# A graph and expert kernel: node numbers in their own PSUM bank, and a tile's own rows added by TensorE

## The chip, the cores and the metric

The kernel runs on one core of a Trainium2 chip. The metric is the device time of one execution in microseconds (us), as the median of several runs. The engines are named as the profile names them: PE is TensorE (PEld its weight loads), DVE is VectorE, ACT is ScalarE, POOL is GpSimd and SP is SyncE.

## What is computed

There are 12,500 nodes with 256 features, and 200,000 edges (src, dst), sorted by dst. A graph layer is followed by a layer of eight experts, of which each token uses the best two:

```python
x = x + relu((segment_sum(ln(x)[src], dst) + ln(x)) @ weight1)      # ln: layer norm
t = ln(x)
p = softmax(t @ router_w.T);  combine = the two largest, scaled to sum 1
out = t
for e in range(8):
    out = out + combine[:, e:e+1] * (gelu(t @ w1[e] + b1[e]) @ w2[e] + b2[e])
x = x + out
```

## The kernel before

**Table.** A first stage normalizes x and stores each row twice as float16, a high part and the low rest, in `table` in DRAM (1 KB a row).

**Gather.** The edges are taken in 49 rounds (`ITERS`) of 8 slots (`SLOTS`), 512 edges a slot, from the highest dst down. For each slot POOL issues four indirect DMAs (L361), each of which fetches 128 rows of `table` into `rows`. Before it fills a slot again it waits for `slot_free`, which PE raises when it has gone on to the next slot.

**Sums.** For a slot, DVE writes a one-hot matrix (`one_hot`, L498) that compares the node number of each column, `node_row` (128 float16 numbers in SBUF), shifted by `tile_base`, with the dst of each edge, `dst_f`. PE multiplies it by the gathered rows into the PSUM bank `sums` (`sum_group`, L764, four products). Where a tile of 128 nodes ends inside a slot, DVE adds high and low parts (`park_tile`, L529), SP stores the tile to `park` in DRAM, and the slot is multiplied again for the next tile. The one-hot of slot u + 1 is written in `walk` of slot u.

**Units.** A pair of tiles (256 nodes) is a unit of the rest of the work. There are 49, and each is spread over the eight slots of one round: after `walk(it, u)` every engine runs `part(m, u)`. PE's part computes expert u's hidden layer (`hidden`, L793, 12 products) and the output of the expert before (`output`, L809, 12 products). Between them stand the small steps of the unit on the graph side, which run one unit ahead of the experts:

- u = 0: DVE adds the tiles' own rows to their sums (`add_self`, L633, two additions of 128x512, for the high and the low part). PE computes the router's `logits` (L840).
- u = 1: PE turns the sums (`transpose_agg`, L821, four transposes into `ps_t`), and ACT copies them back (L972).
- u = 2: PE multiplies them by `weight1` (`graph_product`, L830, into `ps_g`).
- u = 3: DVE reads `ps_g` in `residual` (L641). PE turns the combine weights into `ps_t` (L866).
- u = 4: PE forms the bias sum (L874, into `ps_g`), which DVE adds in `add_bias` (L625) in u = 5.
- u = 7: PE turns the normed tokens into `ps_t` (L852); ACT and DVE split them into `tok_hi` and `tok_lo` (L959, L688), and DVE writes `base` (L693).

So ps_t and ps_g are two of the eight banks of PSUM. `sums` has two, `ps_h` two and `ps_y` two. Each engine's order is that of its own program; semaphores join them. In a round DVE goes from `base` (L693) of u = 7 through the loop's end and start to the one-hot of slot 1, which it writes in `walk` of slot 0. PE has meanwhile the work of u = 0.

SP loads a unit's sums and own rows ahead (`load_sums`), at slot 5 of the round before. The loads wait until the buffers are free.

Of the kernel before, what the change touches and what calls it, by code (L numbers as in the profile page):

```python
# [35 lines left out]
P = 128  # L36
# [21 lines left out]
EPS = 1e-5  # L58
FSCALE = 1024.0
FAR = 1 << 20  # L60
SETUP_STEPS = 13
NEWTON = 3
SQRT_STEPS = 3 + 3 * NEWTON
LN_STEPS = SQRT_STEPS + 1
# [3 lines left out]
def build(nc, x, src, dst, group_max, gw, router_t, w1, b1, w2, b2, out):  # L68
# [7 lines left out]
    with ExitStack() as stack:  # L76
        def sbuf(name, cols, dtype=F32, parts=P):
            return stack.enter_context(nc.sbuf_tensor(name, [parts, cols], dtype))
# [18 lines left out]
        ends = sbuf("ends", MAXES, I32, 1)  # L97
        node_row = sbuf("node_row", P, F16)
        part_col = sbuf("part_col", 1)
        ident = sbuf("ident", P)  # L100
        expert_row = sbuf("expert_row", EXPERTS)
        scratch_act = sbuf("scratch_act", 1)
        ones_col = sbuf("ones_col", 1)
# [38 lines left out]
        ps_h = [psum("ps_h_even"), psum("ps_h_odd")]  # L142
        ps_y = [psum("ps_y_even"), psum("ps_y_odd")]
        ps_t = psum("ps_t")
        ps_g = psum("ps_g")

        x_in = [sem(f"ln_x_loaded_{k}") for k in range(LN_BUFFERS)]
        t_out = [sem(f"table_stored_{k}") for k in range(LN_BUFFERS)]
# [13 lines left out]
        onehot_ready, onehot_free, parked = sem("onehot_ready"), sem("onehot_free"), sem("tile_parked")  # L162
        in_dram = sem("sum_stored")
        x_tile, self_tile, stored = sem("x_tile_loaded"), sem("self_rows_loaded"), sem("tile_stored")
        agg_ready, agg_added, agg_sum, agg_t = sem("agg_loaded"), sem("self_rows_added"), sem("agg_transposed_sum"), sem("agg_transposed")
        gnn_done, front, normed_ready, base_ready = (sem(n) for n in (
            "graph_product_done", "front_vector_step", "tokens_normed", "base_ready"))
        tok_t, tok_hi_ready, tok_lo_ready = sem("tokens_transposed"), sem("token_hi_ready"), sem("token_lo_ready")
# [68 lines left out]
        def _(sp):  # L237
# [44 lines left out]

            def load_sums(m, below):

                lone_wait(agg_added, 2 * m + 2)
                sp.dma_start(by_half(self_rows[:, :]), half_of(table[last_row_pair(below)])).then_inc(self_tile, 16)
                lone_wait(gnn_done, m + 1)
                sp.dma_start(by_half(agg), half_of(park[last_row_pair(below)])).then_inc(agg_ready, 16)
# [85 lines left out]
        def _(v):  # L374
# [80 lines left out]
            v.memset(mv[:, :], 0.0).then_inc(parked, 1)  # L455
            v.memset(comb_a[:, :], 0.0).then_inc(in_dram, 32)
            v.memset(comb_b[:, :], 0.0).then_inc(stored, 16)
            v.memset(scratch[:, :], 0.0).then_inc(agg_added, 2)
            over_batches(v, ln_batch)
            last = LN_BATCHES - 1  # L460
            lone_wait(feat_ready, (last - LN_BUFFERS + 1) * LN_TILES)
# [4 lines left out]


            v.wait_ge(iotas, 5)
            own(v.tensor_scalar(ident[:, :], node_row[:, :], part_col[:, 0:1], None, ALU.is_equal))
            v.wait_ge(consts, 16 * 6)  # L470
            own(v.tensor_copy(group_max_f, group_max_i))
            own(v.tensor_copy(dst_f[:, 0:GROUPS * CHUNKS], dst_i))
# [6 lines left out]
            own(v.tensor_scalar(reaches, group_max_f, tile_start[:, 0:1], None, ALU.is_ge))  # L479
            assert n == SETUP_STEPS  # L480
            v.wait_ge(counted, 1)
            own(v.tensor_copy(reached, ps_g[0:1, :]))
            v.wait_ge(set_up, n)
            own(v.tensor_tensor(ends[:, 0:MAXES - 1], reached[:, 0:MAXES - 1], reached[:, 1:MAXES], ALU.subtract))
            v.wait_ge(set_up, n)
# [7 lines left out]
            def one_hot(group, i):  # L493

                s = v.snap(step, min_val=0, max_val=GROUPS + TILES + 2)
                v.wait_ge(onehot_free, s + 1)
                at = (s & (RING - 1)) * (CHUNKS * P)
                v.scalar_tensor_tensor(  # L498
                    onehot[:, bass.ds(at, CHUNKS * P)].rearrange("p (c n) -> p c n", n=P),
                    node_row[:, :].unsqueeze(1).to_broadcast([P, CHUNKS, P]),  # L500
                    tile_base[:, bass.ds(i, 1)],
                    dst_f[:, bass.ds(group * CHUNKS, CHUNKS)].unsqueeze(2).to_broadcast([P, CHUNKS, P]),
                    ALU.add, ALU.is_equal).then_inc(onehot_ready, 1)
                v.reg_add(step, step, 1)
# [117 lines left out]
            def add_bias(m):  # L622
                v.wait_ge(bias_done, m + 1)
                v.wait_ge(y_added, m * EXPERTS + 8)
                v.tensor_tensor(acc[:, :], acc[:, :], ps_g[:, :], ALU.add).then_inc(bias_added, 1)  # L625

            def add_self(m):

                v.wait_ge(agg_ready, m * 16 + 16)
                v.wait_ge(self_tile, m * 16 + 16)  # L630
                own_rows = self_rows[:, :].rearrange("p (h s d) -> p h s d", h=2, s=2)
                for s in (0, 1):
                    v.tensor_tensor(by_half(agg), by_half(agg), own_rows[:, :, s, :], ALU.add).then_inc(agg_added, 1)  # L633
                    if s == 0:
                        v.wait_ge(agg_added, 2 * m + 3)

            def residual(m):

                v.wait_ge(gnn_done, m + 2)
                v.wait_ge(x_tile, m * 16 + 16)  # L640
                v.scalar_tensor_tensor(x1[:, :], ps_g[:, :], 0.0, x1[:, :],  # L641
                                       ALU.max, ALU.add).then_inc(front, 1)
                v.wait_ge(front, m * FRONT_STEPS + 1)
                for h in (0, 1):
                    ins = v.bn_stats(stats[:, 6 * h:6 * h + 6], x1[:, h * D:(h + 1) * D])
                ins.then_inc(front, 1)
                lone_wait(front, m * FRONT_STEPS + 2)
                for h in (0, 1):
                    ins = v.bn_aggr(mv[:, 2 * h:2 * h + 2], stats[:, 6 * h:6 * h + 6])
                ins.then_inc(front, 1)  # L650
# [12 lines left out]

            def part(m, u, has_front=True):

                if u == 0 and has_front:
                    add_self(m)
                if u == 1:
                    read_logits(m)
                if u == 2:  # L670
                    combine_weights(m)
                if u == 3 and has_front:
                    residual(m)
                if u == 6 and has_front:
                    scale(m, range(9, SQRT_STEPS))
                    normalize(m)
                add_output(m, u)
                if u == 1:
                    top_experts(m)
                if u == 4:  # L680
                    if has_front:
                        scale(m, range(0, 5))
                if u == 5:
                    if has_front:
                        scale(m, range(5, 9))
                if u == EXPERTS - 1 and has_front:
                    v.wait_ge(tok_hi_ready, m + 1)
                    v.tensor_tensor(tok_lo[:, :], ps_t[:, :], tok_hi[:, :].bitcast(F32),  # L688
                                    ALU.subtract).then_inc(tok_lo_ready, 1)
                hid_low(m, u)  # L690
                if u == EXPERTS - 1 and has_front:
                    v.wait_ge(normed_ready, m + 1)
                    v.tensor_tensor(base[:, :], x1[:, :], normed, ALU.add).then_inc(base_ready, 1)  # L693
                if u == 5:
                    add_bias(m)
# [37 lines left out]
        def _(pe):  # L733

            pe.wait_ge(set_up, SETUP_STEPS)
            pe.matmul(ps_g[0:1, :], ones_col[0:TILES, :], reaches[0:TILES, :], start=True, stop=True).then_inc(counted, 1)
            pe.wait_ge(ready, 1)

            for done in (agg_sum, gnn_done):
# [75 lines left out]
            def transpose_agg(m):  # L815

                pe.wait_ge(route, m * ROUTE_STEPS + 1)
                pe.wait_ge(agg_added, 2 * m + 4)
                for k in range(HALVES):
                    for h in (0, 1):  # L820
                        mm = pe.transpose(ps_t[:, k * P2 + h * P:k * P2 + (h + 1) * P],  # L821
                                          agg[:, h * D + k * P:h * D + (k + 1) * P], ident[:, :])
                mm.then_inc(agg_sum, 1)

            def graph_product(m):
                pe.wait_ge(agg_t, m + 1)
                for h in (0, 1):
                    for k in range(HALVES):
                        at = k * P2 + h * P
                        mm = pe.matmul(ps_g[:, h * D:(h + 1) * D], agg[:, at:at + P], gw_sb[:, k * D:(k + 1) * D],  # L830
                                       start=(k == 0), stop=(k == HALVES - 1))
                mm.then_inc(gnn_done, 1)

# [12 lines left out]
            def part(m, u, has_front=True):  # L846

                if u == EXPERTS - 1 and has_front:
                    pe.wait_ge(normed_ready, m + 1)
                    for k in range(HALVES):  # L850
                        for h in (0, 1):
                            mm = pe.transpose(ps_t[:, k * P2 + h * P:k * P2 + (h + 1) * P],  # L852
                                              normed[:, h * D + k * P:h * D + (k + 1) * P], ident[:, :])
                    mm.then_inc(tok_t, 1)
# [6 lines left out]
                if u == 2 and has_front:  # L861
                    graph_product(m)
                if u == 3:
                    pe.wait_ge(route, (m + 1) * ROUTE_STEPS)
                    for h in (0, 1):
                        mm = pe.transpose(ps_t[0:EXPERTS, h * P:(h + 1) * P],  # L866
                                          comb[:, h * EXPERTS:(h + 1) * EXPERTS], ident[:, :])
                    mm.then_inc(comb_td, 1)
                if u == 4:
                    if has_front:  # L870
                        pe.wait_ge(front, m * FRONT_STEPS + 1)
                    pe.wait_ge(comb_tr, m + 1)
                    for h in (0, 1):
                        mm = pe.matmul(ps_g[:, h * D:(h + 1) * D], comb_t[:, h * P:(h + 1) * P], b2_sb[:, :],  # L874
                                       start=True, stop=True)
                    mm.then_inc(bias_done, 1)

# [146 lines left out]
```

## Time and profile before

| | |
|---|---|
| median of 3 runs | 2203.59 us (2200.36 to 2206.17) |
| the profiled execution | 2201.15 us |
| its span, first to last instruction | 2199.3 us |
| PE busy | 1916.7 us, 87% |
| DVE busy | 1580.0 us, 72% |
| POOL busy | 1545.3 us, 70% |
| ACT busy | 723.4 us, 33% |
| mean granted TensorE clock | 0.973 |

The table's stage ends at 107 us and the rounds of gathers fill 109 to 2131 us. What follows is the last units' work. The page's chain of work leads back from the last instruction; "issue" in it is time in which the engine waited for nothing that the profile shows. The page's matmul records are pipelined, so a group's time is read from the starts.

### The profile page before, as it was taken

To read this page: it belongs to the slowest core of one execution; us is meant where nothing else is said; L and a number is where in the kernel's file an instruction comes from. 1 tells how busy PE (TensorE), PEld (TensorE's weight loads), DVE (VectorE), ACT (ScalarE), POOL (GpSimd) and SP (SyncE) were. 2 spreads that over 40 slices of the span, in tenths; PEclk is the share of its full clock that TensorE was granted. 3 is DMA by queue.
4 is the path that set the end of the run, shared out by engine and by line. 5 is a ranking of instruction groups with operands and counts; after the bars stand their busy time and mean duration, and the time that the engine had idled before them with its cause. 6 is when DMAs were issued, how large, how long until landed. Compare 5 with 4: busy or idle time off the path is not lost.

```text
span 2199.3 us, 53689 instructions
## 1 busy us (share of the span) xinstructions
PE 1916.7 (87%) x13064; PEld 1597.6 (73%) x13065; DVE 1580.0 (72%) x4196; ACT 723.4 (33%) x1514; POOL 1545.3 (70%) x1577
## 2 busy tenths in 40 slices
PE   0049999999999999999999999999999899899999
PEld 0018777877777777777787777777777777777778
DVE  9837777777777777777777767767667667666666
ACT  6713232323332332333232332333232333232334
POOL 0077777777777777777777777777777777777750
PEclk9999999999999999999999999999999999999999
DMA  6664454454444444544544444444444444444430
GB/s 251 244 193 139 135 144 139 133 143 136 137 140 137 137 140 136 140 134 133 144 134 134 140 134 133 135 135 132 132 132 129 134 130 131 131 129 127 129 107 16
DMA packets 210243, 304.67 MB, mean 139 GB/s; under 512 B 88376, under 2 KB 155968, under 8 KB 209984
## 3 DMA queue, kind: packets, MB, share of 16 engines
q0 software_dynamic: 75264, 205.62, 33.2%
q1 hardware_dynamic: 118832, 70.63, 11.0%
q10 hardware_dynamic: 15888, 26.22, 3.3%
q14 instruction: 250, 2.05, 0.3%
q8 instruction: 9, 0.15, 0.0%
HBM read 263.27 MB, written 39.06 MB: 137 GB/s over the span
## 4 chain that ended last, share of the span: by engine, by line
POOL 68%; issue 24%; DVE 3%; PE 2%; POOLq 1%; ACT 1%; DMA 1%; DVEq 0%; SPq 0%; ACTq 0%
POOL arena L361 68%; DVE stats L417 1%; POOLq L353 1%; PE ps_y_odd L809 1%; PE ps_h_odd L793 0%; PE ps_h_even L793 0%; ACT arena L921 0%; PE ps_y_even L809 0%; DVE ln_mv L430 0%; DVE ln_work L229 0%; DVE ln_work L228 0%; DVE ln_rstd L230 0%; POOLq L367 0%; DMA feature_table<-arena 0%; DMA arena<-edge_sums 0%
## 5 line engine op out<-in xcount | busy, mean ns | idle before, releaser
L361 POOL DMA_INDIRECT arena<-feature_table,idx x1568 | 1544.4, 985 | 584.9 <-issue 477.5
L764 PE MATMUL sums<-arena,onehot 128*128 128x512 f16 x1960 | 519.5, 396 | 159.2 <-DVE onehot L498 104.4
L498 DVE SCALAR_TENSOR_TENSOR onehot<-node_row,tile_base,dst_f 128x512 f16 x491 | 359.8, 749 | 225.1 <-issue 199.2
L764 PEld LDWEIGHTS sums<-arena,onehot 128*128 x1960 | 185.2, 99 | 356.5 <-issue 228.2
L961 ACT ACTIVATE ps_h_odd<-ps_h_odd,b_sb 128x256 f32<-128x256 f32 x400 | 161.8, 444 | 695.1 <-PE ps_h_odd L793 685.0
L961 ACT ACTIVATE ps_h_even<-ps_h_even,b_sb 128x256 f32<-128x256 f32 x400 | 162.2, 444 | 497.7 <-PE ps_h_even L793 497.7
L601 DVE TENSOR_TENSOR hid_lo<-ps_h_odd,hid_hi 128x512 fp32r<-128x512 f32 x200 | 138.1, 690 | 120.4 <-ACT hid_hi L966 117.9
L793 PE MATMUL ps_h_odd<-tok_hi,w_hi 128*128 128x256 f32 x800 | 201.6, 335 | 0.3 <-issue 0.3
L793 PE MATMUL ps_h_even<-tok_hi,w_hi 128*128 128x256 f32 x800 | 192.6, 322 | 7.8 <-issue 5.8
L793 PEld LDWEIGHTS ps_h_even<-tok_hi,w_hi 128*128 128x128 f32 x800 | 132.8, 191 | 57.8 <-issue 39.8
L793 PE MATMUL ps_h_odd<-tok_lo,w_hi 128*128 128x256 f32 x800 | 169.7, 295 | 0.0
L601 DVE TENSOR_TENSOR hid_lo<-ps_h_even,hid_hi 128x512 fp32r<-128x512 f32 x200 | 136.8, 684 | 44.7 <-ACT hid_hi L966 43.4
L793 PE MATMUL ps_h_odd<-tok_hi,w_lo 128*128 128x256 f32 x800 | 168.9, 294 | 0.0
L793 PEld LDWEIGHTS ps_h_odd<-tok_hi,w_hi 128*128 128x128 f32 x800 | 141.6, 205 | 34.2 <-issue 19.1
L809 PE MATMUL ps_y_even<-w_hi,hid_hi 128*128 128x256 f32 x800 | 164.4, 287 | 0.8 <-DVE hid_lo L601 0.4
L809 PE MATMUL ps_y_odd<-w_hi,hid_hi 128*128 128x256 f32 x804 | 161.5, 282 | 0.8 <-DVE hid_lo L601 0.8
L793 PE MATMUL ps_h_even<-tok_lo,w_hi 128*128 128x256 f32 x800 | 161.7, 284 | 0.0
L793 PE MATMUL ps_h_even<-tok_hi,w_lo 128*128 128x256 f32 x800 | 161.6, 283 | 0.0
L809 PE MATMUL ps_y_even<-w_lo,hid_hi 128*128 128x256 f32 x800 | 161.1, 283 | 0.0
L809 PE MATMUL ps_y_odd<-w_hi,hid_lo 128*128 128x256 f32 x804 | 160.7, 281 | 0.0
L809 PE MATMUL ps_y_odd<-w_lo,hid_hi 128*128 128x256 f32 x804 | 160.5, 281 | 0.0
L809 PE MATMUL ps_y_even<-w_hi,hid_lo 128*128 128x256 f32 x800 | 160.4, 282 | 0.0
(125 smaller groups left out, 3278.2 us busy)
## 6 DMA issues: line engine op xcount, KB each, us to landing
arena<-feature_table,idx POOLq DMA_INDIRECT x1568
out<-acc_out ACTq DMA_DIRECT2D x51, 256.0 KB
arena<-in_x SPq DMA_DIRECT2D x14, 896.0 KB, 5.8
feature_table<-arena ACTq DMA_DIRECT2D x14, 896.0 KB, 3.9
edge_sums<-arena SPq DMA_DIRECT2D x98, 128.0 KB
self_rows<-feature_table SPq DMA_DIRECT2D x49, 256.0 KB
arena<-edge_sums SPq DMA_DIRECT2D x49, 256.0 KB
x<-in_x SPq DMA_DIRECT2D x49, 256.0 KB
```

The source lines that it names most:

```text
L353: pool.sem_inc(pool_passed, 1)
L361: pool.indirect_dma_start(rows[:, c * 2 * D:(c + 1) * 2 * D], None, table, bass.IndirectOffsetOnAxis(ap=idx[:, c:c + 1], axis=0)).then_inc ...
L417: ins = v.bn_stats(stats[:, 6 * t:6 * t + 6], ln_x[k][:, t * D:(t + 1) * D])
L498: v.scalar_tensor_tensor(onehot[:, bass.ds(at, CHUNKS * P)].rearrange("p (c n) -> p c n", n=P), node_row[:, :].unsqueeze(1).to_broadcast([ ...
L601: v.tensor_tensor(hid_lo[:, at], ps_h[e & 1][:, :], hid_hi[:, at].bitcast(F32), ALU.subtract).then_inc(hid_lo_ready, 1)
L764: mm = pe.matmul(sums[:, bass.ds(b, 2 * D)], onehot[:, bass.ds(a + j * P, P)], rows[:, c * 2 * D:(c + 1) * 2 * D], start=(first and j == 0 ...
L793: mm = pe.matmul(ps_h[e & 1][:, f * P2:(f + 1) * P2], w[:, wcol(e, k, f):wcol(e, k, f) + P], t[:, k * P2:(k + 1) * P2], start=(n == 0), st ...
L809: mm = pe.matmul(ps_y[e & 1][:, h * D:(h + 1) * D], t[:, at:at + P], w[:, wcol(e, k):wcol(e, k) + D], start=(n == 0), stop=(n == 3 * HALVE ...
L961: g = act.activation(ps_h[e & 1][:, f * P2:(f + 1) * P2], ps_h[e & 1][:, f * P2:(f + 1) * P2], ACT.Gelu, bias=b1_sb[:, e * HALVES + f:e * ...
```

## The change

The one-hots read the node numbers from a PSUM bank of their own, `node_wide`, as float32, instead of from `node_row` in SBUF. For that the bank of `ps_g` is given up, and all small products share `ps_t`. So PE waits before the turn of the combine weights (u = 3) until `residual` has read the graph product, and before the turn of the tokens (u = 7) until `add_bias` has read the bias sum. DVE's `add_self` is gone: PE turns the sums by a product with the unit matrix and adds, into the same place, products of the own rows' high and low parts with a float16 unit matrix.

```diff
-        ident = sbuf("ident", P)
+        ident, ident16 = sbuf("ident", P), sbuf("ident16", P, F16)
...
-        ps_g = psum("ps_g")
+        node_wide = psum("node_wide")
...
             def load_sums(m, below):
-                lone_wait(agg_added, 2 * m + 2)
+                lone_wait(agg_sum, m + 1)
...
+            own(v.tensor_copy(node_wide[:, 0:P], node_row[:, :]))
...
                 v.scalar_tensor_tensor(
                     onehot[:, bass.ds(at, CHUNKS * P)].rearrange("p (c n) -> p c n", n=P),
-                    node_row[:, :].unsqueeze(1).to_broadcast([P, CHUNKS, P]),
+                    node_wide[:, 0:P].unsqueeze(1).to_broadcast([P, CHUNKS, P]),
...
-            def add_self(m):
-
-                v.wait_ge(agg_ready, m * 16 + 16)
-                v.wait_ge(self_tile, m * 16 + 16)
-                own_rows = self_rows[:, :].rearrange("p (h s d) -> p h s d", h=2, s=2)
-                for s in (0, 1):
-                    v.tensor_tensor(by_half(agg), by_half(agg), own_rows[:, :, s, :], ALU.add).then_inc(agg_added, 1)
-                    if s == 0:
-                        v.wait_ge(agg_added, 2 * m + 3)
...
             def transpose_agg(m):
 
                 pe.wait_ge(route, m * ROUTE_STEPS + 1)
-                pe.wait_ge(agg_added, 2 * m + 4)
+                pe.wait_ge(agg_ready, m * 16 + 16)
+                pe.wait_ge(self_tile, m * 16 + 16)
                 for k in range(HALVES):
                     for h in (0, 1):
-                        mm = pe.transpose(ps_t[:, k * P2 + h * P:k * P2 + (h + 1) * P],
-                                          agg[:, h * D + k * P:h * D + (k + 1) * P], ident[:, :])
+                        into = ps_t[:, k * P2 + h * P:k * P2 + (h + 1) * P]
+                        pe.matmul(into, agg[:, h * D + k * P:h * D + (k + 1) * P], ident[:, :],
+                                  start=True, stop=False)
+                        for s in (0, 1):
+                            at = (2 * h + s) * D + k * P
+                            mm = pe.matmul(into, self_rows[:, at:at + P], ident16[:, :],
+                                           start=False, stop=(s == 1))
                 mm.then_inc(agg_sum, 1)
...
                 if u == EXPERTS - 1 and has_front:
                     pe.wait_ge(normed_ready, m + 1)
+                    pe.wait_ge(bias_added, m + 1)
...
                 if u == 3:
+                    if has_front:
+                        pe.wait_ge(front, m * FRONT_STEPS + 1)
                     pe.wait_ge(route, (m + 1) * ROUTE_STEPS)
...
                 if u == 4:
-                    if has_front:
-                        pe.wait_ge(front, m * FRONT_STEPS + 1)
                     pe.wait_ge(comb_tr, m + 1)
```

The other lines of the diff put `ps_t` for `ps_g` in the graph product, the bias sum, the residual and the setup.

On PE, in u = 1, between the last rows of expert 0's output and the sums of slot 2, there stand before (`arena` holds the sums, L759 is the wait for a one-hot):

```order
L809 MATMUL ps_y_even<-w_hi,hid_lo 128x256 x2
L817 ISA
L818 ISA
L821 MATMUL ps_t<-ident,arena 128x128 x4
L759 ISA
L764 ISA
```

and in the changed kernel:

```order
L798 MATMUL ps_y_even<-w_hi,hid_lo 128x256 x2
L806 ISA
L807 ISA
L812 MATMUL ps_t<-ident,arena 128x128
L816 MATMUL ps_t<-ident,self_rows 128x128 x2
L812 MATMUL ps_t<-ident,arena 128x128
L816 MATMUL ps_t<-ident,self_rows 128x128 x2
L812 MATMUL ps_t<-ident,arena 128x128
L816 MATMUL ps_t<-ident,self_rows 128x128 x2
L812 MATMUL ps_t<-ident,arena 128x128
L816 MATMUL ps_t<-ident,self_rows 128x128 x2
L748 ISA
```

Four transposes have become four full products and eight more of float16 rows, at the same place.

On DVE, from the one-hots of slot 0's walk to expert 7's output of the unit before, there stand before:

```order
L504 REGISTER_ALU
L520 UNCONDITIONAL_BRANCH
L629 ISA
L633 TENSOR_TENSOR arena<-arena,self_rows 128x512
L635 ISA
L633 TENSOR_TENSOR arena<-arena,self_rows 128x512
L607 ISA
L608 REGISTER_ALU
L617 SCALAR_TENSOR_TENSOR acc<-ps_y_even,comb,acc 128x256 x2
L601 TENSOR_TENSOR hid_lo<-ps_h_even,hid_hi 128x512
```

and in the changed kernel:

```order
L505 REGISTER_ALU
L521 UNCONDITIONAL_BRANCH
L608 ISA
L609 REGISTER_ALU
L618 SCALAR_TENSOR_TENSOR acc<-ps_y_even,comb,acc 128x256 x2
L602 TENSOR_TENSOR hid_lo<-ps_h_even,hid_hi 128x512
```

The two additions and their waits are gone, and nothing has come in their place.

## Rows read from the trace of the kernel before

**Rows 1.** The page, chain that ended last, shares of the span by engine.
```profile
POOL 68%; issue 24%; DVE 3%; PE 2%; POOLq 1%; ACT 1%; DMA 1%; DVEq 0%; SPq 0%; ACTq 0%
```

**Rows 2.** Groups by line: xcount | busy us, mean ns | idle before, and its releasers.
```profile
L361 POOL DMA_INDIRECT arena<-feature_table,idx x1568 | 1544.4, 985 | 584.9 <-issue 477.5
L498 DVE SCALAR_TENSOR_TENSOR onehot<-node_row,tile_base,dst_f 128x512 f16 x491 | 359.8, 749 | 225.1 <-issue 199.2
...
L633 DVE TENSOR_TENSOR arena<-arena,self_rows 128x512 f32<-128x512 f32 x98 | 67.5, 689 | 2.7 <-DMA arena<-edge_sums 1.0
```

**Rows 3.** Line L361 alone: duration ns min/median/max, first and last start us.
```profile
L361 POOL DMA_INDIRECT arena<-feature_table,idx x1568: 942/946/2159, 109.0 to 2129.7; - x196
```

**Rows 4.** Timeline, DVE beside POOL: start us, us, instruction, idle time before it.
```profile
1000.46 0.69 DVE L601 TENSOR_TENSOR hid_lo<-ps_h_odd,hid_hi 128x512 fp32r<-128x512 f32 x1
...
1000.57 0.95 POOL L361 DMA_INDIRECT arena<-feature_table,idx  x1 [0.30 <-issue]
...
1007.68 0.75 DVE L498 SCALAR_TENSOR_TENSOR onehot<-node_row,tile_base,dst_f 128x512 f16 x1 [0.44 <-issue]
...
1008.14 1.11 POOL L361 DMA_INDIRECT arena<-feature_table,idx  x1 [0.30 <-issue]
...
1028.70 0.68 DVE L693 TENSOR_TENSOR base<-x,arena 128x512 f32<-128x512 f32 x1
...
1028.74 1.46 POOL L361 DMA_INDIRECT arena<-feature_table,idx  x1 [0.30 <-issue]
```

**Rows 5.** Waits of PE, 162 to 1400 us: us in total, times, longest us.
```profile
PE sums L764 <- DVE onehot L498: 56.9, 28, 2.6
```

**Rows 6.** Waits of PE, 1400 to 2200 us.
```profile
PE sums L764 <- DVE onehot L498: 34.5, 19, 2.4
PE sums L764 <- DMA arena<-feature_table,idx: 25.6, 21, 2.3
```

**Rows 7.** Timeline at a round's turn, DVE and PE.
```profile
1069.82 0.69 DVE L601 TENSOR_TENSOR hid_lo<-ps_h_odd,hid_hi 128x512 fp32r<-128x512 f32 x1 [0.64 <-ACT hid_hi L966]
1070.43 0.68 DVE L693 TENSOR_TENSOR base<-x,arena 128x512 f32<-128x512 f32 x1
1075.24 0.75 DVE L498 SCALAR_TENSOR_TENSOR onehot<-node_row,tile_base,dst_f 128x512 f16 x1 [4.13 <-issue]
...
1073.87 0.37 PE L840 MATMUL ps_t<-router,tok_lo 128*128 128x8 f32 x2
1076.15 1.60 PE L764 MATMUL sums<-arena,onehot 128*128 128x512 f16 x4 [1.92 <-DVE onehot L498]
```

**Rows 8.** Windows, slot 1's sums to hidden 7: us, busy by engine, PEclk, DMA, GB/s.
```profile
586.30:617.26 30.96, 30.92 (x216) 25.90 (x217) 26.43 (x71) 9.52 (x21) 23.65 (x25) 1.00 0.49 141
627.00:657.96 30.96, 30.92 (x216) 25.90 (x217) 26.17 (x71) 9.52 (x21) 23.65 (x25) 1.00 0.50 141
...
1157.40:1189.50 32.10, 32.06 (x215) 27.23 (x216) 26.19 (x71) 9.51 (x21) 24.42 (x25) 0.95 0.48 136
```

**Rows 9.** Timeline of PE: small products, and a slot's sums.
```profile
1040.07 0.60 PE L821 MATMUL ps_t<-ident,arena 128*128 128x128 f32 x4
...
1044.22 1.89 PE L830 MATMUL ps_g<-gw_sb,arena 128*128 128x256 f32 x8
...
1073.64 0.37 PE L840 MATMUL ps_t<-router,tok_hi 128*128 128x16 f32 x2
...
1050.73 1.03 PE L764 MATMUL sums<-arena,onehot 128*128 128x512 f16 x4
```

**Rows 10.** Timeline, DVE and PE in u = 3.
```profile
1008.35 0.68 DVE L641 SCALAR_TENSOR_TENSOR x<-ps_g,x 128x512 f32<-128x512 f32 x1
...
1009.64 0.38 PE L866 MATMUL ps_t<-ident,comb 128*8 128x128 f32 x2
```

**Rows 11.** Timeline of PE, a wait for gathered rows, and one after the last gather.
```profile
1508.97 1.03 PE L764 MATMUL sums<-arena,onehot 128*128 128x512 f16 x4 [1.61 <-DMA arena<-feature_table,idx]
...
2144.90 0.50 PE L809 MATMUL ps_y_even<-w_hi,hid_hi 128*128 128x256 f32 x2 [0.39 <-DVE hid_lo L601]
```

More of the change, by code:

```diff
@@ L60 @@
 FAR = 1 << 20
-SETUP_STEPS = 13
+SETUP_STEPS = 1 + 14
 NEWTON = 3
@@ L164, in build @@
         x_tile, self_tile, stored = sem("x_tile_loaded"), sem("self_rows_loaded"), sem("tile_stored")
-        agg_ready, agg_added, agg_sum, agg_t = sem("agg_loaded"), sem("self_rows_added"), sem("agg_transposed_sum"), sem("agg_transposed")
+        agg_ready, agg_sum, agg_t = sem("agg_loaded"), sem("agg_transposed_sum"), sem("agg_transposed")
         gnn_done, front, normed_ready, base_ready = (sem(n) for n in (
@@ L457, in _ @@
             v.memset(comb_b[:, :], 0.0).then_inc(stored, 16)
-            v.memset(scratch[:, :], 0.0).then_inc(agg_added, 2)
             over_batches(v, ln_batch)
@@ L468, in _ @@
             v.wait_ge(iotas, 5)
+            own(v.tensor_copy(node_wide[:, 0:P], node_row[:, :]))
             own(v.tensor_scalar(ident[:, :], node_row[:, :], part_col[:, 0:1], None, ALU.is_equal))
+            own(v.tensor_scalar(ident16[:, :], node_row[:, :], part_col[:, 0:1], None, ALU.is_equal))
             v.wait_ge(consts, 16 * 6)
@@ L481, in _ @@
             v.wait_ge(counted, 1)
-            own(v.tensor_copy(reached, ps_g[0:1, :]))
+            own(v.tensor_copy(reached, ps_t[0:1, :]))
             v.wait_ge(set_up, n)
@@ L624, in add_bias @@
                 v.wait_ge(y_added, m * EXPERTS + 8)
-                v.tensor_tensor(acc[:, :], acc[:, :], ps_g[:, :], ALU.add).then_inc(bias_added, 1)
-            def add_self(m):
-                v.wait_ge(agg_ready, m * 16 + 16)
-                v.wait_ge(self_tile, m * 16 + 16)
-                own_rows = self_rows[:, :].rearrange("p (h s d) -> p h s d", h=2, s=2)
-                for s in (0, 1):
-                    v.tensor_tensor(by_half(agg), by_half(agg), own_rows[:, :, s, :], ALU.add).then_inc(agg_added, 1)
-                    if s == 0:
-                        v.wait_ge(agg_added, 2 * m + 3)
+                v.tensor_tensor(acc[:, :], acc[:, :], ps_t[:, :], ALU.add).then_inc(bias_added, 1)
             def residual(m):
@@ L640, in residual @@
                 v.wait_ge(x_tile, m * 16 + 16)
-                v.scalar_tensor_tensor(x1[:, :], ps_g[:, :], 0.0, x1[:, :],
+                v.scalar_tensor_tensor(x1[:, :], ps_t[:, :], 0.0, x1[:, :],
                                        ALU.max, ALU.add).then_inc(front, 1)
@@ L664, in part @@
             def part(m, u, has_front=True):
-                if u == 0 and has_front:
-                    add_self(m)
                 if u == 1:
@@ L735, in _ @@
             pe.wait_ge(set_up, SETUP_STEPS)
-            pe.matmul(ps_g[0:1, :], ones_col[0:TILES, :], reaches[0:TILES, :], start=True, stop=True).then_inc(counted, 1)
+            pe.matmul(ps_t[0:1, :], ones_col[0:TILES, :], reaches[0:TILES, :], start=True, stop=True).then_inc(counted, 1)
             pe.wait_ge(ready, 1)
@@ L829, in graph_product @@
                         at = k * P2 + h * P
-                        mm = pe.matmul(ps_g[:, h * D:(h + 1) * D], agg[:, at:at + P], gw_sb[:, k * D:(k + 1) * D],
+                        mm = pe.matmul(ps_t[:, h * D:(h + 1) * D], agg[:, at:at + P], gw_sb[:, k * D:(k + 1) * D],
                                        start=(k == 0), stop=(k == HALVES - 1))
@@ L869, in part @@
                 if u == 4:
-                    if has_front:
-                        pe.wait_ge(front, m * FRONT_STEPS + 1)
                     pe.wait_ge(comb_tr, m + 1)
                     for h in (0, 1):
-                        mm = pe.matmul(ps_g[:, h * D:(h + 1) * D], comb_t[:, h * P:(h + 1) * P], b2_sb[:, :],
+                        mm = pe.matmul(ps_t[:, h * D:(h + 1) * D], comb_t[:, h * P:(h + 1) * P], b2_sb[:, :],
                                        start=True, stop=True)
```

## The prediction

> **What bounds the kernel now.** The page's chain is read first. It follows POOL for 68% of the span and gives 24% to "issue" [rows 1]: the 1568 indirect DMAs and the pauses between them. The page's groups and the view of line L361 show the price: median 0.946 us, mean 0.985 us, a pause of 477.5 / 1567 = 0.305 us before each, starts from 109.0 to 2129.7 us [rows 2, 3]. The pauses are never longer, so POOL waits for no slot. A round of 32 gathers takes 32 x (0.946 + 0.305) = 40.0 us, and 1568 x (0.985 - 0.946) = 61 us in all is time above the median, 1.25 us a round: 41.3 us.
>
> The timeline shows where these 61 us come from. The gather at 1008.14 took 1.11 us, 0.16 above the median; a one-hot on DVE ended at 1008.43, 0.13 us after the gather's start plus that 0.16. The gather at 1028.74 took 0.51 us more, and L693 ended at 1029.38, again start + 0.13 + 0.51. Both DVE instructions read two operands from SBUF. The L601 at 1000.46, with one operand in PSUM, lay over the gather at 1000.57, and it kept its 0.95 us [rows 4]. Reading every gather over 0.955 us in this way puts 205 of them (46.7 us) down to a one-hot, 41 (5.4 us) to L633, 17 (6.6 us) to L693 and 3 (3.0 us) to the splitting of weights at the start. So a gather's start is held until such an instruction ends.
>
> The chain names one path only, and a second one is as long. I ask what PE waits for. From 162 to 1400 us it never waits for gathered rows, but 28 times, 56.9 us in all, for a one-hot [rows 5]; from 1400 us on it waits 34.5 us for one-hots and 25.6 us, 21 times, for rows [rows 6]. The one-hot waits stand at the turn of a round, once a unit [rows 7]: hidden 7 ends, ACT and then DVE (L601, L693) work it off, DVE's loop turns in 4.1 to 4.8 us of "issue", the one-hot of slot 1 is written, and only then does PE go on, after 1.9 us of idling. From there to the end of hidden 7, PE is busy without a hole: 30.92 of 30.96 us, the same to 0.01 us in two rounds with as many tiles' ends [rows 8]. So PE has a **loop of its own**: an unbroken stretch of work and then a fixed chain through ACT and DVE (6.3 us from L601's start to slot 1's sums [rows 7]). A unit took 627.00 - 586.30 = 40.70 us by it [rows 8], the others 39 to 44 us, by their tiles' ends, the clock and late rows. POOL's 41.3 us is the other loop. In the first two thirds PE sets the pace of the end, in the last third they take turns.
>
> **The change part by part.**
>
> *One-hots from PSUM.* A one-hot then has one operand in SBUF, like L601, and the rows above say that gathers are no longer held by it: -46.7 us on POOL. Its own time is 749 ns [rows 2]; L601 with a PSUM operand takes 0.69 us [rows 4] and L633 with both in SBUF 689 ns [rows 2], so the source costs nothing to be seen. Bounds: 690 to 750 ns. One such step (two where a tile ends) lies in the fixed chain, so this is 0 to -5 us over 49 units. I take 0, as the broadcast and the scalar by pointer stay.
>
> The Trainium skill (SBUF — State Buffer, "Who interferes with whom") states that two SBUF inputs of DVE block only a GpSimd instruction that reads SBUF, and infers that writing DMA descriptors is not stalled by them. By that rule L693 and the one-hots hold no gather, and the change would leave POOL at its 41.3 us a round. The rows contradict that: these gathers end later by just what was left of the DVE instruction [rows 4]. My forecast hangs on neither, since PE's loop decides it.
>
> *add_self gone.* DVE loses 67.5 us of work [rows 2], and POOL 5.4 us of holds. On PE's loop it lies nowhere: it follows the one-hot for slot 1, and PE finds its next operands ready. Its end was 3 us ahead of the transposes in every unit. Only at the two ends, where DVE is pressed, does it give back something: the 0.39 us wait at 2144.90 and one like it, and about 0.8 us at the first round: -1.6 us together [rows 11].
>
> *The turn with the addition.* Here PE pays. The starts are what counts. Four transposes take (0.60 - 0.27) / 3 = 0.11 us each, 0.44 us [rows 9]. A full float32 product is two records (L830: four products, eight records), at (1.89 - 0.38) / 7 = 0.216 us for 256 columns, 0.108 for 128; short products such as L840 come every 0.115 us, though they have 16 and 8 columns (two from 1073.64 to 1073.87 [rows 7, 9]), which is the floor that their weight loads set. Eight records: 0.92 us. A float16 product of 512 columns takes (1.03 - 0.38) / 3 = 0.217 us [rows 9], so 0.054 for 128 if its load is hidden, 0.115 if it is not. No row shows one; the load of float16 weights is the shorter one, so I take 0.057. Eight: 0.46 us. The sum is 0.92 + 0.46 - 0.44 = **0.94 us a unit**, between 0.42 (eight records at 0.108, float16 products free beside them) and 1.40. It stands in u = 1, in the middle of the unbroken stretch, so nothing covers it: 49 x 0.94 = +46.1 us (21 to 69).
>
> *The moved waits.* In u = 3 PE now waits for `residual`. L641 ends at 1009.03 and L866 starts at 1009.64 [rows 10]; this 0.6 us is the least that any of the 49 units has (18 lie at 0.57 to 0.61, the others at 1.7 or more). Both ends hang on PE's sums of slot 3, so the distance stays: 0. Behind the waiting turn stand slot 4's sums and hidden 4, so it would be paid at once if the cover went. In u = 7 `add_bias` is done 3 us or more ahead: 0. SP's load of the own rows waits for the transposes instead of the additions, but is asked for four slots later: 0. The setup's two short steps on DVE are under 0.5 us.
>
> *What becomes hidden.* With PE slower and POOL faster (40.0 us and the rest of the holds, 40.2), rows are always there. Of the 25.6 us of late waits for rows [rows 6, 11], seven (5.2 us) stand before slot 0, where the one-hot wait behind them would swallow the gain; the other 20.5 us go: -20.5 us. PE's lag grows by some 2 us a round until POOL waits for slots, which costs PE nothing.
>
> *The clock.* After the idling at a round's turn the granted clock falls to half for 3.4 us in 35 of 47 rounds; the window at 1157.40 took 1.14 us more than its like for it [rows 8]. The idling of 1.9 us stays. The waits for rows that go take perhaps three such falls with them: -3 us.
>
> Sum against the profiled execution: 2201.2 + 46.1 - 20.5 - 1.6 - 3 = 2222 us. This execution lies 2.4 us under the median of the runs, inside their spread of 5.8, so I leave it at **2222 us**, +0.8%.
>
> **Rivals.**
>
> *POOL is the one bound, as the page's chain says.* Then its 52 us come off, and the tail behind the last gather (2199 - 2131 = 68 us) grows by one unit's 0.94: 2201 - 52 + 1 = 2150 us. For it: 92% of the chain. Against: PE's waits. In 1238 us it never waited for rows [rows 5].
>
> *The turn costs PE nothing*, because something in u = 1 or 2 has slack. Then only waits go: 2201 - 20.5 - 1.6 - 3 = 2176 us. Against: 30.92 of 30.96 us busy [rows 8].
>
> *The clock's falls go* (faster, the other side). Place: the 3.4 us after each turn. Price: 1.1 us each, 35 of them. A longer unit shifts where the idling lies from round to round. From 22 falls fewer the change is faster than before; with all gone, 2222 - 36 = 2186 us. Against: the idling is as long as before.
>
> *The float16 products are cheap*: 0.42 to 0.6 us a unit, 2196 to 2206 us, no change.
>
> *A new wait at u = 3.* If `residual` comes 0.6 us later or its signal is slow, each 0.1 us beyond costs 18 x 0.1 = 2 us, and 1 us later 2222 + 18 = 2240 us.
>
> *The change doesn't free POOL* (the page's rule): PE's loop with +0.94 us has the same pace as POOL's 41.3 us or is slower, and the result is 2222 to 2228 us, within the forecast's range.
>
> **How the numbers follow.** Chances: forecast 0.66 (2207 to 2240, from 0.65 to 1.3 us a unit), cheap products 0.12, clock 0.07, POOL alone 0.06, turn free 0.04, new wait 0.05. No change means within 0.3%, about what a measurement here can tell, 2197 to 2210 us. Slower 0.71, same 0.13, faster 0.16. The range from 2194 to 2240 us leaves out the three fast cases and half of the new wait, under 2 in 10.
>
> **What would show it.** In the changed profile the L361 mean is near 0.95 us; PE's waits for rows are gone after 162 us; POOL waits for slots, with pauses above 0.3 us; the same windows of PE are 31.9 us; the twelve products of the turn take about 1.4 us by their starts. It would be wrong if PE's one-hot waits at the turn shrank by as much as the turn grew, or if the window stayed at 31.0 us.

## The result, and the profile after

The changed kernel takes 2145.23 us (2143.59 to 2152.03, 4 runs) against 2204.06 us for the kernel before: a ratio of 0.9734, 95% interval 0.9712 to 0.9756. The prediction was 2222 us, slower. It was wrong in its sign and by 77 us. The profiled execution has a span of 2150.2 us, 49 less than before. It is the slowest of the four (2152.0 us), and that of the kernel before (2201.2 us) lies a little under its median, so 10 of the 59 us between the medians stand in no trace.

From the page of the changed kernel: span, busy time by engine, the queue that brings instructions, the chain, and the groups that answer to [rows 2].

```profile
span 2150.2 us, 54622 instructions
...
PE 1928.1 (90%) x13652; PEld 1611.2 (75%) x13653; DVE 1527.9 (71%) x4099; ACT 723.6 (34%) x1514; POOL 1495.6 (70%) x1577
...
q14 instruction: 15, 0.12, 0.0%
...
POOL 67%; issue 25%; PE 3%; DVE 3%; POOLq 1%; ACT 1%; DMA 0%; DVEq 0%; ACTq 0%
...
L361 POOL DMA_INDIRECT arena<-feature_table,idx x1568 | 1494.7, 953 | 584.9 <-issue 477.7
L753 PE MATMUL sums<-arena,onehot 128*128 128x512 f16 x1960 | 507.9, 387 | 91.8 <-DMA arena<-feature_table,idx 65.3
L499 DVE SCALAR_TENSOR_TENSOR onehot<-node_wide,tile_base,dst_f 128x512 f32 x491 | 359.0, 748 | 113.3 <-issue 65.4
```

The mean gather fell from 985 [rows 2] to 953 ns, 50 us over 1568, and that is the 49 us of the span. The one-hot costs what it did, 748 ns. But this says only what the end followed, not why PE let it. That stands in two other places. The first is a line of the page of before that I had not read:

```profile
q14 instruction: 250, 2.05, 0.3%
```

Before, 250 packets (8.2 KB each) brought instructions to the core; now it is 15. The difference is 235 = 47 x 5: **five packets for each turn of DVE's loop**. The times of the packets in the trace agree. Before, DVE stands still at the turn of the loop 47 times, for 3.96 to 4.83 us, and two or three packets start in each of these stretches: in the one of [rows 7], which lasts from 1071.11 to 1075.24 us, they start at 1071.18, 1071.80 and 1075.11. The other packets follow while the round runs. In the changed kernel no packet starts between 194 and 2091 us. The second is PE's waits in the changed kernel, 162 to 1400 us and then 1400 to 2150 us, which answer to [rows 5, 6]:

```profile
PE sums L753 <- DMA arena<-feature_table,idx: 17.5, 23, 1.3
PE sums L753 <- issue: 7.7, 30, 0.3
```

```profile
PE sums L753 <- DMA arena<-feature_table,idx: 33.4, 31, 2.4
```

In these stretches there is no wait for a one-hot any more, where there were 47 (91 us). PE waits for rows in both stretches, and POOL for no slot (the pauses are still 477.7 us for 1567), so POOL sets the pace. At a round's turn the timeline, to be laid beside [rows 7], shows why:

```profile
1006.50 0.68 DVE L682 TENSOR_TENSOR base<-x,arena 128x512 f32<-128x512 f32 x1
...
1007.70 0.75 DVE L499 SCALAR_TENSOR_TENSOR onehot<-node_wide,tile_base,dst_f 128x512 f32 x1 [0.51 <-issue]
...
1010.12 1.04 PE L753 MATMUL sums<-arena,onehot 128*128 128x512 f16 x4
```

`base` is followed by the next round's one-hot after 0.51 us of idling, not 4.13 us, and the one-hot stands ready 1.7 us before PE asks for it. With no idling there, most of the clock's falls go as well: the granted clock is at its lower level, 1.2 GHz, in 8 stretches of the execution, where there were 35, and its mean is 0.993, where it was 0.973.

### The profile page after: what moved, and what is told of

It reads as the page before. It is cut to its first block, busy times and chain, and to the rows that moved or that the text cites. A ratio compares the mean times of both kernels' runs of the same rounds, so it can differ in the third digit from the quotient of the medians.

```text
span 2150.2 us, 54622 instructions
## 1 busy us (share of the span) xinstructions
PE 1928.1 (90%) x13652; PEld 1611.2 (75%) x13653; DVE 1527.9 (71%) x4099; ACT 723.6 (34%) x1514; POOL 1495.6 (70%) x1577
## 4 chain that ended last, share of the span: by engine, by line
POOL 67%; issue 25%; PE 3%; DVE 3%; POOLq 1%; ACT 1%; DMA 0%; DVEq 0%; ACTq 0%
POOL arena L361 67%; DVE stats L417 1%; POOLq L353 1%; PE ps_h_odd L782 1%; PE ps_y_odd L798 1%; PE ps_h_even L782 1%; PE ps_y_even L798 1%; ACT arena L917 0%; DVE ln_mv L430 0%; DVE ln_work L229 0%; DVE ln_work L228 0%; DVE ln_rstd L230 0%; POOLq L367 0%; DMA feature_table<-arena 0%; DVE arena L436 0%
## 5 line engine op out<-in xcount | busy, mean ns | idle before, releaser
L361 POOL DMA_INDIRECT arena<-feature_table,idx x1568 | 1494.7, 953 | 584.9 <-issue 477.7
L753 PE MATMUL sums<-arena,onehot 128*128 128x512 f16 x1960 | 507.9, 387 | 91.8 <-DMA arena<-feature_table,idx 65.3
L499 DVE SCALAR_TENSOR_TENSOR onehot<-node_wide,tile_base,dst_f 128x512 f32 x491 | 359.0, 748 | 113.3 <-issue 65.4
L753 PEld LDWEIGHTS sums<-arena,onehot 128*128 x1960 | 180.2, 98 | 285.2 <-issue 159.2
L782 PE MATMUL ps_h_odd<-tok_hi,w_hi 128*128 128x256 f32 x800 | 190.9, 320 | 1.7 <-issue 1.7
L782 PE MATMUL ps_h_odd<-tok_lo,w_hi 128*128 128x256 f32 x800 | 160.8, 282 | 0.0
L782 PE MATMUL ps_h_odd<-tok_hi,w_lo 128*128 128x256 f32 x800 | 160.1, 281 | 0.0
L798 PE MATMUL ps_y_even<-w_hi,hid_hi 128*128 128x256 f32 x800 | 159.5, 281 | 0.0
L782 PEld LDWEIGHTS ps_h_odd<-tok_hi,w_hi 128*128 128x128 f32 x800 | 132.3, 190 | 29.0 <-issue 11.4
```

Of the source, the lines that this page charges most:

```text
L361: pool.indirect_dma_start(rows[:, c * 2 * D:(c + 1) * 2 * D], None, table, bass.IndirectOffsetOnAxis(ap=idx[:, c:c + 1], axis=0)).then_inc ...
L499: v.scalar_tensor_tensor(onehot[:, bass.ds(at, CHUNKS * P)].rearrange("p (c n) -> p c n", n=P), node_wide[:, 0:P].unsqueeze(1).to_broadcas ...
L753: mm = pe.matmul(sums[:, bass.ds(b, 2 * D)], onehot[:, bass.ds(a + j * P, P)], rows[:, c * 2 * D:(c + 1) * 2 * D], start=(first and j == 0 ...
L782: mm = pe.matmul(ps_h[e & 1][:, f * P2:(f + 1) * P2], w[:, wcol(e, k, f):wcol(e, k, f) + P], t[:, k * P2:(k + 1) * P2], start=(n == 0), st ...
L798: mm = pe.matmul(ps_y[e & 1][:, h * D:(h + 1) * D], t[:, at:at + P], w[:, wcol(e, k):wcol(e, k) + D], start=(n == 0), stop=(n == 3 * HALVE ...
```

## The experiments

"Loads code" below means 250 packets on the queue of instructions, "no" means 15. Times are medians, each beside runs of the kernel before on its chip (2204 to 2205 us).

| kernel | loads code | one-hots from | own rows added by | us |
|---|---|---|---|---|
| before | yes | SBUF | DVE | 2204 |
| e3 | no | SBUF | DVE | 2210 |
| e1 | no | SBUF | TensorE | 2198 |
| e2 | yes | PSUM | DVE | 2161 |
| e5 | no | PSUM | DVE | 2152 |
| e4 | yes | PSUM | TensorE | 2212 |
| changed | no | PSUM | TensorE | 2145 |

### e1: the addition by TensorE alone

```diff
-                        mm = pe.transpose(ps_t[:, k * P2 + h * P:k * P2 + (h + 1) * P],
-                                          agg[:, h * D + k * P:h * D + (k + 1) * P], ident[:, :])
+                        pe.matmul(into, agg[:, h * D + k * P:h * D + (k + 1) * P], ident[:, :],
+                                  start=True, stop=False)
+                        for s in (0, 1):
+                            at = (2 * h + s) * D + k * P
+                            mm = pe.matmul(into, self_rows[:, at:at + P], ident16[:, :],
+                                           start=False, stop=(s == 1))
...
-                if u == 0 and has_front:
-                    add_self(m)
```

> The addition by TensorE alone; one-hots still read node_row from SBUF, and ps_g keeps its bank. DVE's loop body is 5 instructions shorter than before. Theory (code length): before, the body was just too long for what DVE can keep of its program, and every turn of the loop loaded code again: 5 packets of 8 KB a round on the queue of instructions, 3.6 us of standing at the taken branch. With the shorter body these packets go (about 15 in all instead of 250), DVE's one-hot waits on PE vanish, but gathers are still held by one-hots, some 45 to 60 us in all, and POOL's end sets the time: 2190 to 2203 us. Rival (the prediction's sum): the turn of the loop stays 4.4 us and PE's loop is 0.94 us longer in each unit: 2220 us or more.

Measured: 2198.07 us, ratio 0.997 (0.9959 to 0.9981). The page shows

```profile
q14 instruction: 15, 0.12, 0.0%
...
L361 POOL DMA_INDIRECT arena<-feature_table,idx x1568 | 1541.0, 983 | 584.8 <-issue 477.7
```

The added TensorE work did not make it slower. Taking DVE's additions away ended the loading of code at the turns. The gathers are held as before (983 ns), and the time hardly moves.

### e2: one-hots from PSUM alone

```diff
-                    node_row[:, :].unsqueeze(1).to_broadcast([P, CHUNKS, P]),
+                    node_wide[:, 0:P].unsqueeze(1).to_broadcast([P, CHUNKS, P]),
```

`ps_t` is shared as in the change; `add_self` and the four transposes stay.

> One-hots from PSUM alone, with the shared bank ps_t; the own rows are still added by DVE and turned by four transposes. DVE's loop body is as long as before. Theory: the holds on gathers go (L361 mean from 985 to about 953 ns), but code is still loaded at each turn (about 250 packets), so PE's own loop sets the time: 2170 to 2185 us. Rival (POOL alone is the bound): 2150 us, as in the changed kernel.

Measured: 2160.74 us, ratio 0.9798 (0.9771 to 0.9824), 9 us under the lower end of what was expected. The page, and then POOL's waits:

```profile
q14 instruction: 250, 2.05, 0.3%
...
PE 72%; issue 13%; DVE 5%; ACT 5%; DVEq 2%; DMA 2%; SPq 0%; ACTq 0%
...
L361 POOL DMA_INDIRECT arena<-feature_table,idx x1568 | 1503.7, 959 | 585.2 <-issue 449.1
```

```profile
POOL arena L361 <- PE sums L765: 26.2, 86, 0.3
```

The gathers are nearly free (959 ns), and for the first time POOL waits for PE to free a slot, 86 times. The chain that ended last goes through PE for 72% of the span, where it went through POOL for 68% [rows 1]. So here PE's loop sets the pace. My sum for that loop (2176 us, from taking the waits for rows off) was 15 us too high. The waits of PE for rows in the whole execution, before and in e2, account for 9.5 of these:

```profile
PE sums L764 <- DMA arena<-feature_table,idx: 44.8, 24, 10.6
```

```profile
PE sums L765 <- DMA arena<-feature_table,idx: 14.8, 2, 9.9
```

They fell by 30.0 us, and the sum had taken off 20.5. Where the rest lies stays open.

### e3: the kernel before with a shorter program

No round takes DVE's Else branch with these inputs (every round of the loop has a unit), so its body can be cut without a change of the work.

```diff
                 with v.Else():
                     v.reg_mov(here, count[0])
-                    with v.Fori(0, SLOTS) as u:
-                        walk_alone(it * SLOTS + u)
                     load_ends(it + 1)
```

> The kernel before with the Else branch of DVE's loop cut to a few instructions. No round takes that branch with these inputs, so the work that runs is the same, and only the program's length differs. Theory: no code is loaded at the turns (about 15 packets), the one-hot of slot 1 follows base (L693) within 2 us instead of 4.4, the clock's falls after the turn go, and PE then waits for rows instead. POOL's end still sets the time, with 45 to 65 us of holds: 2190 to 2205 us. Rival (length doesn't matter): the gap stays 4.4 us.

Measured: 2210.05 us, ratio 1.0022 (1.0008 to 1.0035), 5 us above what was expected. The page, and PE's waits:

```profile
q14 instruction: 15, 0.12, 0.0%
...
L361 POOL DMA_INDIRECT arena<-feature_table,idx x1568 | 1556.9, 993 | 585.0 <-issue 477.6
```

```profile
PE sums L762 <- DMA arena<-feature_table,idx: 107.5, 98, 11.6
```

The page counts 53689 instructions run, exactly as before, so code that no round runs decided whether code was loaded. But ending it gains nothing by itself. PE, freed, waits for rows, and POOL's end sets the time. The gathers are even held a little longer (993 against 985 ns, 12 us over 1568). Read as in the prediction, one-hots hold 224 gathers for 53.6 us (205 and 46.7 before) and L633 holds 44 for 8.6 us (41 and 5.4 before): DVE's instructions now fall differently against the gathers.

### e4: the changed kernel with a longer program

```diff
                     load_ends(it + 1)
+                    for _ in range(12):
+                        v.memset(scratch[:, :], 0.0)
```

> The changed kernel with 12 memsets put into the Else branch, which no round takes: nothing more runs, the body is just 12 instructions longer, 7 more than before. Theory: code is loaded at each turn again (about 250 packets), the turn costs 4.4 us, the clock's falls come back, and PE's loop with the 0.9 us of the new turn in it sets the time: 2205 to 2230 us, which is what the prediction had summed. Rival (length doesn't matter): 2145 us, as the changed kernel.

Measured: 2212.09 us, ratio 1.0052 (1.0031 to 1.0073). Twelve instructions that never run (54622 are run, as without them) cost 67 us. The page with the chain that ended last, the waits of POOL, the two windows of PE that answer to [rows 8], and the turn of the round:

```profile
q14 instruction: 250, 2.05, 0.3%
...
PE 73%; issue 13%; DVE 5%; ACT 5%; DVEq 2%; DMA 1%; SPq 0%; ACTq 0%
...
L361 POOL DMA_INDIRECT arena<-feature_table,idx x1568 | 1493.9, 953 | 625.2 <-issue 471.0
```

```profile
POOL arena L361 <- PE sums L755: 44.3, 71, 2.5
```

```profile
598.50:630.23 31.73, 31.73 (x228) 26.85 (x229) 24.84 (x69) 9.57 (x21) 23.31 (x25) 1.00 0.50 141
639.80:673.06 33.26, 33.26 (x228) 28.38 (x229) 24.82 (x69) 9.53 (x22) 23.42 (x25) 0.95 0.47 134
```

```profile
1015.52 0.69 DVE L530 TENSOR_REDUCE arena<-sums  x1 [4.11 <-issue]
...
1016.67 0.75 DVE L499 SCALAR_TENSOR_TENSOR onehot<-node_wide,tile_base,dst_f 128x512 f32 x1 [0.47 <-issue]
...
1017.59 0.60 PE L755 MATMUL sums<-arena,onehot 128*128 128x512 f16 x2 [1.47 <-DVE onehot L499]
```

This is the world that the prediction described, down to the sign: a chain through PE, free gathers, POOL waiting for slots, the turn 4.1 us of "issue", PE idling 1.5 us behind it, windows of 31.7 us. It forecast 2222 us, or 2207 to 2240 with this mechanism; this is 2212.

### e5: one-hots from PSUM, addition on DVE, shorter program

The edits of e2 and e3 together.

> One-hots from PSUM, own rows still added by DVE, and the Else branch that no round takes cut short, so that no code is loaded at the turns. Neither one-hot nor code slows anything; what is left against the changed kernel is that DVE adds the rows (L634 holds some gathers, 5 to 10 us in all) and that PE has the cheap turn. Theory (two loops, each with its own brake): POOL sets the time, so PE's 0.94 us a unit saved buy nothing: 2148 to 2158 us. Rival (the addition on TensorE is itself what made the changed kernel fast): 2161 us, as with one-hots from PSUM alone.

Measured: 2151.93 us, ratio 0.9771 (0.9749 to 0.9792), as the two-loop theory had it. The shorter program takes 9 us off e2 (the intervals just touch), and the chain goes through POOL again (67%, as in the changed kernel). Against the changed kernel e5 is 7 us slower, but that is not clear of noise: the intervals overlap, and one of the changed kernel's four runs took 2152.0 us. The mean gather is 953 ns in both profiles. What the addition on DVE costs here is therefore not shown, and nothing of TensorE's extra work is to be seen.

### e6, e8, e9: where the step lies

Four, one and two memsets in the Else branch of the changed kernel, in place of e4's twelve.

> The changed kernel with 4 memsets in the Else branch that no round takes: its DVE body is 4 instructions longer, one less than before's. This asks where the step lies. If the limit is between the two (packets of code about 15 or about 250, nothing in between), the time is either 2145 us or about 2212 us. A theory in which the cost grows with each instruction would give something between, about 2190 us.

> The changed kernel with 1 memset in the Else branch that no round takes. The limit lies between 1 and 4 added instructions. One look at the packets of code: about 15 and 2145 us if one fits, about 250 and 2212 us if not.

> The same with 2 memsets: about 15 packets and 2145 us if two fit, about 250 and 2212 us if not.

Measured: 2211.61 us with four, ratio 1.0033 (1.0018 to 1.0049); with one 2219 us and with two 2207 us, one run each. All three pages have the same line:

```profile
q14 instruction: 250, 2.05, 0.3%
```

So it is a step, and it lies **between no and one added instruction**. One more instruction in that place, and the changed kernel loads code at every turn.

Whether the loop's length or the place where it ends decides is not shown. Every edit that made the body longer or shorter also moved its end, and its start moved by one instruction at most; no run keeps the length and moves the loop.

### e7: the last large instruction with two operands in SBUF

```diff
-                    v.tensor_tensor(base[:, :], x1[:, :], normed, ALU.add).then_inc(base_ready, 1)
+                    for h in (0, 1):
+                        at = slice(h * D, (h + 1) * D)
+                        ins = v.tensor_scalar(base[:, at], x1[:, at], plus1[:, h:h + 1], shift[:, h:h + 1],
+                                              ALU.mult, ALU.subtract)
+                    ins.then_inc(base_ready, 1)
```

`plus1` is 1 + rstd and `shift` is mean * rstd; the Else branch is cut as in e3.

> The changed kernel, with base written by two tensor_scalar instructions from x1 and two scalars a row (x1 * (1 + rstd) - mean * rstd) in place of x1 + normed, and the Else branch cut short to make room for the added instructions. The last large DVE instruction of a unit with two operands in SBUF (L682) is gone, which held 12 gathers for 4.6 us in all. If POOL sets the time in the changed kernel: 4 us less, 2141 us. If tensor_scalar from SBUF holds gathers as much, or PE's loop is near: no change, 2145 us.

Measured: 2143.41 us (2141.93 to 2143.88), ratio 0.9726 (0.9708 to 0.9744). The mean gather is 948 ns, and the instructions in the place of L682 hold 4 gathers for 0.2 us, where L682 held 12 for 4.6. So the hold is gone. But the time is 2 us below the changed kernel, not 4, and the interval overlaps its 0.9734 (0.9712 to 0.9756): that POOL gained by it is not shown. The kernel isn't slower, and it has room for more instructions in DVE's loop, which the changed kernel has not.

## Why the prediction was wrong

**The step that failed** is the one that called DVE's turn of the loop ("4.1 to 4.8 us of issue") part of a *fixed chain*. It was not fixed. About 3.6 us of it (4.13 us at the turn before, 0.51 in the changed kernel) was code being loaded again at each turn. The change takes five instructions of DVE out of the body (the program lists 407 from the loop's head to its end before and 402 after), and five were just enough: with one instruction put in again, code is loaded (e8). I noticed the row, found no releaser for "issue", and carried the number over without asking what it was. e3 and e4 show the cause from both sides: cutting a branch that never runs removes the load, and padding it brings the load back. The one-hot waits of PE at the turn, which shrank from 47 to none while the turn's products grew, are the sign of being wrong that the prediction had named.

**What followed from it.** With a turn of 4.4 us PE's loop was about 41 us and would have grown by 0.94; without it, PE's window of 31.87 us (two tile ends, full clock, from 528.30) and 6.2 us from the end of hidden 7 to slot 1's sums make 38.1 us for a unit with two tile ends, under POOL's 32 x (0.949 + 0.305) = 40.1:

```profile
528.30:560.17 31.87, 31.79 (x230) 26.85 (x230) 24.54 (x68) 9.53 (x21) 24.25 (x26) 1.00 0.49 140
```

So the +46 us was never paid, and the -20.5 us for waits for rows was wrong too: PE now waits 51 us for rows in the two stretches above, where it had waited 25.6.

**What held.** Point by point:

- *Gathers held by one-hots, and freed by PSUM*: right. 985 to 953 ns is 50 us; the prediction had 52 for one-hots and L633 together. e2 has 959 ns with the one-hots alone moved. So the rival in which the change doesn't free POOL is out.
- *The price of the turn on PE*: 0.94 us forecast. The window grew from 30.96 [rows 8] to 31.87, which is 0.91, and e4 against e2 gives 2212.1 - 2160.7 = 51.4 us, 1.05 a unit, where PE's loop decides. The turn itself shows its parts; the float16 products come at 0.055 us each, as taken, and the sums follow 1.50 us after its start:

```profile
571.81 0.38 PE L812 MATMUL ps_t<-ident,arena 128*128 128x128 f32 x2
572.03 0.27 PE L816 MATMUL ps_t<-ident,self_rows 128*128 128x128 f16 x2
...
573.31 1.03 PE L753 MATMUL sums<-arena,onehot 128*128 128x512 f16 x4
```

- *Two loops of about the same length*: right, and it is what makes the table above odd to read. From before, freeing the gathers alone gives 44 us, ending the code loads alone nothing, and both together 52 (e5).
- *The one-hot's own time unchanged*: right, 748 ns. *The wait of u = 3 costs nothing*: right; the least distance between `residual` and the turn is 0.59 us after, 0.57 before.
- *add_self off the path*: half wrong. Its 67.5 us of DVE time were indeed worth little: e5, which keeps it, is at most some 7 us slower. But its **instructions** decided whether code was loaded at each turn, and that was its effect here.
- *The clock's falls stay*: wrong, for the same cause. They hung on PE's idling at the turn: 8 of 35 are left, and in e4, where the idling is back, there are 36.

The rival "POOL is the one bound" had 2150 us, and the number is near. Its reason, that PE's loop doesn't matter, is wrong: e2 stands at 2161 and e4 at 2212 with gathers as free as in the changed kernel. I gave it 0.06 because PE had not waited for rows in 1238 us. That showed that PE's loop was as long as POOL's, not that it would stay so. A rival "the turn of the loop goes with the change" was missing altogether.

The Trainium skill (Runtime: NRT & Kernel Launch, "Instruction fetch mechanics") states that most engines keep 32 KiB of instructions, or 512 of them, in two blocks, and that a taken branch to code outside these waits for a fetch. The trace agrees that the turn waits for a fetch: packets start in each of the 47 stretches in which DVE stands still. It doesn't show the limit as a length. The loop's body is 402 listed instructions without loading and 403 with it, both fewer than 512.

## What to carry to other kernels

Look at the queue of instructions on the page. A count that grows with a loop's rounds (here five packets for each of 47 turns) means that the loop's code is loaded again and again, and each turn costs the engine some 3.6 us here. Then an edit's effect on the **code** of each engine's loop, branches that never run included, belongs in the sum beside its work: its length, and perhaps where it lies. And where two loops of equal length decide, price each change against both: removing either brake alone shows little, and "issue" that has no releaser is a question, not a constant.

## What the runs showed that was not expected

- One instruction in a branch that no round takes: 15 or 250 packets, 2145 or 2207 to 2219 us (e6, e8, e9).
- How steadily one cause carried through the study: gathers are held wherever the one-hot has two operands in SBUF, in e1, e3 (983, 993 ns) against e2, e4, e5 (959, 953, 953 ns).
- Ending the code loads alone made the kernel 0.2% slower (e3), and its gathers were held for longer, 993 against 985 ns.
